# Gated cross-attention block: the feed-forward part behind the last maximum, and a new head

## The chip, the cores and the metric

The kernel runs on one core of a Trainium2 chip. The core's engines are TensorE (PE), VectorE (DVE), ScalarE (ACT) and GpSimd (POOL); SyncE (SP) only issues transfers. Each engine works off its own queue in order and waits on semaphores for the others. The metric is the device time of one execution in microseconds (us).

## The reference

```python
x = x + tanh(g_xattn[0]) * xattn(layernorm(x), ctx, ctx)        # x: 16 x 128 x 256, ctx: 16 x 128 x 64
x = x + tanh(g_ffn[0])  * ffn(layernorm(x), up_w, down_w, up_s, down_s, out_s)
# xattn: 32 query heads of width 8, 8 key/value heads (4 query heads share one)
scores = einsum('bkgsd,bktd->bkgst', q, k) / sqrt(8);  out = einsum('bkgst,bktd->bkgsd', softmax(scores), v)
# ffn: weights are the signs of up_w (1024 x 256) and down_w (256 x 1024)
hidden = relu(einsum('bsd,hd->bsh', x, sign(up_w)) * up_s)
out = einsum('bsh,dh->bsd', hidden, sign(down_w)) * down_s * out_s
```

All of it is float32.

## The kernel before, in words

**Attention.** There are 16 batches `b` of 128 tokens, and 8 units `c` per batch, one for each key/value head with its 4 query heads. Queries are stacked as a high and a low half-precision part (`QS`), transposed by SP's transfers (`stacked`, for batches 2 and up; by PE's `stack` for batches 0 and 1) into `QT`. `scores(u)` multiplies a unit into one of four PSUM slots (halves of `PSA` and `PSB`). `maxima(u)` on DVE takes the row maxima. On POOL, `shift_halves(b, hf)` turns four units' maxima into a high and a low part (`MS`, `MP`), PE transposes them (`shift_back`), DVE copies them out (`shift_out`, L773, into `MT`), and SP writes them into four rows of `QT` (`shifts`, L240), so that `shifted(b, c)`, the second multiplication, gives transposed scores with the maximum subtracted already. ACT takes the exponential (L592), PE sums with the values (`sums`, L976), ACT copies `PO` out (L596), PE transposes it back (`queries_back`, L984), DVE divides (`normalise`, L780 and L784) and POOL adds to `X` (`add_attention`, L350).

**Order of the work.** Each engine's order is written out by hand as a loop over batches `t` and slots `c`. At slot (t, c) DVE does the maximum of unit 8(t+1)+c+3 and PE the scores of unit 8(t+1)+c+7; the shift of a batch's units 4 to 7 is copied out at (t, 1), that of the next batch's units 0 to 3 at (t, 5). POOL does, in each `t`: shift chain of the first half of batch t+1, layer norm and high part of the queries of batch t+4, shift chain of the second half, `add_attention(t-2)`, low part of the queries (`low_queries`, L316). Four times a root (`inverse_roots`, L311) gives the scales for a group of batches: DVE's `aggregates` (with the add L666) precede it, DVE's `offsets` (L672) wait for it.

**Feed-forward.** Four groups of four batches, 8 hidden units each, so 32 units `g`. Per group DVE takes statistics (`norm_batch`, L706; `aggregate_group`, with the add L715), POOL the root (`root_group`, L373), DVE the offsets (`offsets_group`, L721); `apply_batch` gives `XN`, which is split into `XH` (high, low) and transposed by SP (`tokens`) into `XT`. Per unit PE does `up(g)` (L1021), ACT `hidden` (two passes, L554 and L563: full and half precision), DVE `hidden_low` (L738), PE `down(g)` (L1038), two units later. Before the change group 0 is prepared during batches 7 to 12, and its units stand between the attention steps of batches 14 and 15; in that part ACT does one pass per unit (`first_hidden`) and DVE the other (`first_low`).

## Time and profile before

| | us |
|---|---|
| median of 3 runs (lowest, highest) | 209.68 (209.29, 212.36) |
| the profiled execution | 211.87 |
| its span, first to last instruction | 210.1 |
| PE busy | 173.1 (82%) |
| DVE busy | 160.3 (76%) |
| ACT busy | 139.1 (66%) |
| POOL busy | 102.8 (49%) |

Busy shares are averages over the whole span. The view by windows gives them for a stretch, and with them the clock that was granted to PE, as a share of 2.4 GHz; 0.5 is 1.2 GHz. A view in order of time gives start, duration and, in brackets, how long the engine stood idle before an instruction and who ended that.

### The profile page before, as it was taken

Reading aid. Unit: us, or ns where it says so; the run is one execution under the profiler, and the core shown is the slowest. Engines: PE = TensorE matmul, PEld = TensorE weight load, DVE = VectorE, ACT = ScalarE, POOL = GpSimd, SP = SyncE. Lnnn points to the kernel's source line nnn. Section 1 sums busy time; section 2 is a strip of 40 time slices with the busy share of each in tenths; the row PEclk is TensorE's granted clock in tenths of the full one; section 3 lists DMA queues with packets and bytes.
Section 4 is the critical chain, followed back from the end, with each engine's and each line's share of the span. In section 5 each row is a group of like instructions: output and inputs, shape, how many; then the busy total and the mean of one; then the engine's idle time right before and its main releaser. Section 6 shows DMA issues by size and latency. Waiting matters only on the chain.

```text
span 210.1 us, 4191 instructions
## 1 busy us (share of the span) xinstructions
PE 173.1 (82%) x1441; PEld 94.3 (45%) x1441; DVE 160.3 (76%) x356; ACT 139.1 (66%) x247; POOL 102.8 (49%) x209
## 2 busy tenths in 40 slices
PE   3837699599598897987999976989959899999990
PEld 3616345344334443442444431244525566566660
DVE  7595997969699996898999991685482794955644
ACT  2976156568568788366898773578634869877650
POOL 5696976748967898497885940311013002000000
PEclk9985557979969999699999995799996999999998
DMA  5995547838846954228395864200040051080302
GB/s 109 259 355 206 101 62 144 96 63 153 105 90 116 129 107 76 53 58 103 63 95 103 81 139 91 40 15 3 0 100 3 0 145 55 3 170 29 101 3 100
DMA packets 59061, 19.55 MB, mean 93 GB/s; under 512 B 53536, under 2 KB 58784, under 8 KB 59040
## 3 DMA queue, kind: packets, MB, share of 16 engines
q1 hardware_dynamic: 57280, 19.01, 46.2%
q10 hardware_dynamic: 1760, 0.27, 0.9%
q8 instruction: 12, 0.20, 0.4%
q14 instruction: 9, 0.07, 0.1%
HBM read 4.86 MB, written 2.10 MB: 33 GB/s over the span
## 4 chain that ended last, share of the span: by engine, by line
PE 40%; DVE 21%; POOL 12%; ACT 11%; issue 6%; DMA 6%; SPq 2%; ACTq 0%; POOLq 0%; DVEq 0%
PE PO L976 9%; DVE NM L766 7%; PE PSA L1021 5%; PE PT L962 5%; DMA QT<-MT 4%; POOL QS L316 3%; PE PT L1038 3%; DVE HP L738 3%; PE PSB L1038 3%; PE PX L984 3%; ACT HP L563 3%; PE PSA L948 3%; ACT HF L554 3%; PE PSB L948 2%; ACT P L592 2%
## 5 line engine op out<-in xcount | busy, mean ns | idle before, releaser
L592 ACT ACTIVATE P<-PT 128x512 f32<-128x512 f32 x128 | 70.4, 596 | 33.4 <-PE PT L962 31.8
L962 PE MATMUL PT<-QT,KTA 64*128 64x512 f16 x128 | 45.1, 416 | 9.5 <-DMA QT<-MT 4.2
L766 DVE TENSOR_REDUCE NM<-PSA 128x4 f32<-128x512 f32 x64 | 43.0, 672 | 0.0
L766 DVE TENSOR_REDUCE NM<-PSB 128x4 f32<-128x512 f32 x64 | 41.0, 671 | 0.3 <-PE PSB L948 0.2
L976 PE MATMUL PO<-P,VA 128*32 128x512 f32 x256 | 38.4, 674 | 0.8 <-ACT OS L596 0.6
L738 DVE TENSOR_TENSOR HP<-HF,HP 128x512 f16<-128x512 f32 x32 | 22.0, 690 | 19.1 <-ACT HP L563 18.9
L948 PE MATMUL PSA<-KTA,QT 64*128 64x128 bf16 x256 | 26.4, 232 | 6.0 <-DVE NM L766 5.8
L948 PE MATMUL PSB<-KTA,QT 64*128 64x128 bf16 x256 | 27.3, 235 | 2.0 <-DVE NM L766 1.9
L962 PEld LDWEIGHTS PT<-QT,KTA 64*128 64x128 bf16 x128 | 12.1, 97 | 37.3 <-ACT P L592 15.3
L316 POOL TENSOR_TENSOR QS<-Q,QS 128x768 f16<-128x768 f32 (+1 forms) x17 | 27.2, 1603 | 2.0 <-ACT QS L530 1.9
L1021 PE MATMUL PSA<-XT,UT 128*128 128x512 f16 x80 | 22.0, 400 | 1.8 <-DMA UT<-SU 1.8
L350 POOL TENSOR_TENSOR X<-X,AO 128x128 f32<-128x128 f32 x32 | 13.9, 456 | 17.6 <-DVE AO L784 17.6
L361 POOL TENSOR_SCALAR MS<-NM 128x16 f32<-128x16 f32 x32 | 8.6, 268 | 25.4 <-PE PX L997 23.8
L948 PEld LDWEIGHTS PSA<-KTA,QT 64*128 64x128 f16 x256 | 16.0, 99 | 9.1 <-issue 7.3
L948 PEld LDWEIGHTS PSB<-KTA,QT 64*128 64x128 f16 x256 | 17.0, 100 | 4.7 <-DVE NM L766 4.5
L1038 PE MATMUL PSB<-DT,HP 128*128 128x256 f16 x128 | 17.4, 281 | 0.5 <-DVE HP L738 0.5
L1038 PE MATMUL PT<-DT,HP 128*128 128x256 f16 x128 | 16.4, 273 | 1.3 <-DVE HP L738 1.1
L1038 PEld LDWEIGHTS PSB<-DT,HP 128*128 128x128 f16 x128 | 12.4, 101 | 6.2 <-issue 1.7
L1038 PEld LDWEIGHTS PT<-DT,HP 128*128 128x128 f16 x128 | 12.3, 98 | 6.5 <-DVE HP L738 2.5
L596 ACT COPY OS<-PO 128x512 f32<-128x512 f32 x16 | 9.4, 585 | 7.9 <-PE PO L976 7.8
L984 PE MATMUL PX<-IDF,OS 128*128 128x128 f32 x64 | 11.0, 296 | 3.3 <-DVE AO L784 2.6
L373 POOL TENSOR_TENSOR RS<-VE,HALF 128x4 f32<-128x4 f32 x4 | 4.5, 1120 | 17.1 <-DVE VE L715 17.1
(104 smaller groups left out, 253.7 us busy)
## 6 DMA issues: line engine op xcount, KB each, us to landing
out<-X SPq DMA_DIRECT2D x8, 256.0 KB, 2.3
X<-in_x SPq DMA_DIRECT2D x3, 512.0 KB, 10.6
UW<-in_L_ffn_up_weight SPq DMA_DIRECT2D x1, 1024.0 KB, 10.1
DW<-in_L_ffn_down_weight SPq DMA_DIRECT2D x1, 1024.0 KB, 9.9
QT<-MT SPq DMA_DIRECT2D x32, 8.0 KB
QT<-QS SPq DMA_TRANSPOSE x28, 3.1
CTX<-in_ctx SPq DMA_DIRECT2D x1, 384.0 KB, 5.6
X<-in_x SPq DMA_DIRECT2D x1, 384.0 KB, 6.8
```

Source lines behind the costliest of these rows:

```text
L316: nc.gpsimd.tensor_tensor(QS[b % 2][:, rows, 1, 0:ONE].rearrange("p h (r d) -> p h r d", d=D), Q[b % 2][:, rows, :].rearrange("p h (o d) - ...
L350: last = nc.gpsimd.tensor_tensor(xs, xs, AO[b % 2][:, :, :, s, :].rearrange("p g c d -> p c g d"), ALU.add)
L592: nc.scalar.activation(P[t % 2][:, c, :], PT_[c % 2][:, :], ACT.Exp, scale=SCALE).then_inc(exp_done, 1)
L596: nc.scalar.copy(OS[(t - 1) % 2][:, :], PO[:, :]).then_inc(os_ready, 1)
L738: nc.vector.tensor_tensor(HP[g % 4][:, 1, :], HF[g % 2][:, :], HP[g % 4][:, 0, :], ALU.subtract).then_inc(hl_ready, 1)
L766: nc.vector.tensor_reduce(NM[b % 2][:, c // 4, c % 2, c // 2 % 2, :], PSU[u % 4].rearrange("p (g t) -> p g t", g=G), AX.X, ALU.max, negate ...
L948: last = nc.tensor.matmul(PSU[u % 4][:, g * 128:(g + 1) * 128], QT[b % 4][rows, c // 2, g * 128:(g + 1) * 128], KTA[rows, b, c // 2 * 128: ...
L962: nc.tensor.matmul(PT_[c % 2][:, :], KTA[rows, b, c // 2 * 128:c // 2 * 128 + 128], QT[b % 4][rows, c // 2, :], start=True, stop=True).the ...
L976: last = nc.tensor.matmul(PO[32 * c:32 * c + 32, :], VA[:, b, j * 32:j * 32 + 32], P[b % 2][:, j, :], start=hf == 0, stop=hf == 1)
L984: last = nc.tensor.transpose(PX[:, g * 128:(g + 1) * 128], OS[b % 2][:, g * 128:(g + 1) * 128], IDF[:, :])
L1021: last = nc.tensor.matmul(UB[up_bank(g)], UT[:, k, c, :], XT[n % 2][:, p, :, c, :], start=(p == 0 and c == 0), stop=(p == 1 and c == FC - 1))
L1038: last = nc.tensor.matmul(YB[n % 2][i // 2][:, i % 2 * E:i % 2 * E + E], HP[g % 4][:, p, i * 128:(i + 1) * 128], DT[:, :, k, :], start=(k ...
```

## The change

Head: the low parts of the queries of batches 0 and 1 are taken on DVE; POOL does its first two roots and the fill of `VA` ahead of the rest of the keys; the first shift chain and its transpose (into a region of `PO` for batch 0, `shift_bank`) come before the query transposes of batch 1; ten transposes of the constant `IDF` into `PT_[0]` stand on PE behind the units of slots c >= 5 of t = -2 and c >= 1 of t = -1. Adds of a constant after the aggregates, and the scale `UN`, are written as `scalar_tensor_tensor`, which reads `MV` twice (or the new constant `CUP`).

Middle: roots and offsets, key transposes and the signs of the weights stand in other slots; the statistics, root and split of group 0 leave it.

Tail: all of group 0 and 1's statistics, factors, applications (on DVE in place of ACT) and splits follow DVE's last maximum; unit 0 stands on PE in slot 6 of the last batch, unit 1 behind its last slot, and the others after the attention.

```diff
-            return g % 2 if g < 8 else (g - 6) % 4
+            return g % 4
+        def shift_bank(b):
+            return MBANK[0][0:32, 768:896] if b == 0 else MBANK[1][0:32, 0:128]
...
@ SP, after the shift of the second half of batch t
                 if t == B - 3:
-                    up_signs(0)
-                    tokens(0, 0)
+                    up_signs(1)
                 if t == B - 2:
-                    up_signs(1)
-                    down_signs(0)
+                    down_signs(1)
...
@ SP, after the shift of the first half of batch t+1
+                if t == B - 4:
+                    up_signs(0)
                 if t == B - 3:
-                    tokens(0, 1)
-                if t == B - 2:
-                    down_signs(1)
-                if 0 <= t <= 5:
-                    keys(t + 2)
+                    down_signs(0)
+                if t in (0, 2, 3, 4, 5, 6):
+                    keys(2 if t == 0 else t + 1)
-            for p in range(2):
-                tokens(1, p)
+            for n in range(2):
+                for p in range(2):
+                    tokens(n, p)
...
@ POOL
             inverse_roots(0)
-            for r in range(2):
-                pool.wait_ge(hi_ready, r + 1)
-                low_queries(0, slice(16 * r, 16 * r + 16))
             nc.gpsimd.memset(va[1][:, :, :, 0:16], 0.0).then_inc(v_ready, 1)
+            nc.gpsimd.memset(va[1][:, :, :, 17 + D:32], 0.0).then_inc(v_ready, 1)
+            inverse_roots(1)
             rest_of_keys()
-            inverse_roots(1)
-            nc.gpsimd.memset(va[1][:, :, :, 17 + D:32], 0.0).then_inc(v_ready, 1)
+            shift_halves(0, 0)
+            low_queries(2)
             low_keys()
-            pool.wait_ge(hi_ready, halves_of(1))
-            low_queries(1, slice(0, QH))
+            shift_halves(0, 1)
...
+                if t == B - 2:
+                    root_group(0)
                 if has(t, 4):
                     layer_norm(t + 4, 1 if t + 4 < GB else (t + 4) // GB + 1)
                     high_queries(t + 4)
+                if t in (2, 6):
+                    inverse_roots(3 + t // 6)
...
-                if t in (3, 7):
-                    inverse_roots(3 + t // 7)
-                if t == B - 7:
-                    root_group(0)
-                if t == B - 4:
-                    high_group(0)
-                    low_group(0)
...
@ ACT
-                    if (t, c) in ((6, 5), (7, 5), (B - 3, 5), (B - 2, 1)):
-                        sign(1, {6: 0, 7: 1, B - 3: 2, B - 2: 3}[t])
-                    if (t, c) in ((10, 5), (11, 1), (11, 5), (12, 1)):
-                        apply_batch(0, {(10, 5): 0, (11, 1): 1, (11, 5): 2, (12, 1): 3}[(t, c)])
+                    if 2 <= t <= 9 and c == 5:
+                        sign((t - 2) // 4, (t - 2) % 4)
...
@ DVE
-                nc.vector.tensor_scalar(VE1[:, STAT[n]], MV1[:, STAT[n], 1], EPS, None, ALU.add).then_inc(ve_ready, 1)
+                nc.vector.scalar_tensor_tensor(VE1[:, STAT[n]], MV1[:, STAT[n], 1], EPS, MV1[:, STAT[n], 1], ALU.add,
+                                               ALU.max).then_inc(ve_ready, 1)
...
+                if n:
+                    dve.wait_ge(xl_ready, n)
+                dve.wait_ge(nb2_ready, n + 1)
+                nc.vector.tensor_scalar(XN[:, i, :], X[:, b, :], RS2[:, b:b + 1], NB2[:, b:b + 1], ALU.mult,
+                                        ALU.add).then_inc(xn_ready, 1)
...
+            for r in range(2):
+                low_queries(0, slice(16 * r, 16 * r + 16), r + 1)
...
-                    if (t, c) == (4, 0):
-                        offsets(3)
-                    if (t, c) == (8, 0):
-                        offsets(4)
+                    if (t, c) in ((3, 4), (7, 4)):
+                        offsets(3 + t // 7)
...
@ PE
+                    if (t, c) == (B - 1, 6):
+                        up(0)
+                    if (t, c) == (B - 1, 7):
+                        pe.wait_ge(ao_ready, B - 2)
+                        queries_back(B - 2)
+                    if t == -2 and c >= 5 or t == -1 and c >= 1:
+                        warm(PT_[0], 1)
+            up(1)
+            sums(B - 1, 1)
+            down(0)
+            pe.wait_ge(ao_ready, B - 1)
+            queries_back(B - 1)
+            up(2)
+            down(1)
+            up(3)
+            for g in range(4, NG * HK + 2):
                 if g < NG * HK:
                     up(g)
                 down(g - 2)
```

DVE in the head, from the maximum of unit 2 to that of unit 6, before (lines of the kernel before) and now (lines of the changed kernel: L743 is the maximum, L621 the low part of the queries, L750 the shift copy, L800 the copy of batch 1's first transposes, L657 the largest scale):

```order
L766 TENSOR_REDUCE NM<-PSB 128x4 x2
L683 TENSOR_REDUCE uma<-PO 1x1
L766 TENSOR_REDUCE NM<-PSA 128x4
L644 COPY KP<-KP 128x96x32
L766 TENSOR_REDUCE NM<-PSA 128x4
L766 TENSOR_REDUCE NM<-PSB 128x4
L826 COPY QT<-PT 128x1024
```

```order
L743 TENSOR_REDUCE NM<-PSB 128x4 x2
L621 TENSOR_TENSOR QS<-Q,QS 128x32x24
L750 COPY MT<-PO 32x128
L743 TENSOR_REDUCE NM<-PSA 128x4
L800 COPY QT<-PT 128x1024
L743 TENSOR_REDUCE NM<-PSA 128x4
L657 TENSOR_REDUCE uma<-PO 1x1
```

Batch 1's low part and the first shift copy now stand on DVE behind the maximum of unit 3, and the copy of the transposes two maxima earlier.

DVE behind the last maximum and the normalisation of batch 12, before and now; L773 and L750 are the copies of batch 15's shifts, L745 and L738 work on hidden units, L680 is a statistics pass of the feed-forward part, L705 an application, L713 and L720 the split:

```order
L745 TENSOR_SCALAR HF<-PSA,UN 128x512
L738 TENSOR_TENSOR HP<-HF,HP 128x512
L706 BN_STATS ST<-X 128x6 x2
L773 COPY MT<-PX 32x128
L745 TENSOR_SCALAR HF<-PSA,UN 128x512
L738 TENSOR_TENSOR HP<-HF,HP 128x512
L706 BN_STATS ST<-X 128x6 x2
```

```order
L680 BN_STATS ST<-X 128x6 x2
L750 COPY MT<-PX 32x128
L680 BN_STATS ST<-X 128x6 x2
L687 BN_AGGR MV<-ST 128x2 x4
L689 SCALAR_TENSOR_TENSOR VE<-MV 128x4
L667 RECIPROCAL umr<-umg 128x1
L669 SCALAR_TENSOR_TENSOR UN<-US,umr,CUP 128x8
L672 TENSOR_SCALAR fac<-umg,TF 128x1
L675 TENSOR_SCALAR CS<-DS,OSC,fac 128x256
L680 BN_STATS ST<-X 128x6 x2
L696 SCALAR_TENSOR_TENSOR NB<-MV,RS 128x4
L705 TENSOR_SCALAR XN<-X,RS,NB 128x256 x4
```

Work on unit 0 stood here; now group 0's statistics, factors and applications do, and the copy of batch 15's second shift follows them.

PE at the end of the attention part, before (L962 is the second multiplication, L976 the sums, L984 the back-transpose, L1021 an up, L1038 a down) and now (L953 is the second multiplication, L967 the sums, L975 the back-transpose, L1007 an up, L1024 a down):

```order
L976 MATMUL PO<-P,VA 32x512 x4
L1021 MATMUL PSA<-XT,UT 128x512 x4
L962 MATMUL PT<-QT,KTA 128x512
L1038 MATMUL PSB<-DT,HP 128x256 x8
L962 MATMUL PT<-QT,KTA 128x512
L1038 MATMUL PSB<-DT,HP 128x256 x8
L1021 MATMUL PSA<-XT,UT 128x512 x4
L1038 MATMUL PSB<-DT,HP 128x256 x8
L984 MATMUL PX<-IDF,OS 128x128 x4
L976 MATMUL PO<-P,VA 32x512 x4
```

```order
L967 MATMUL PO<-P,VA 32x512 x4
L953 MATMUL PT<-QT,KTA 128x512
L1007 MATMUL PSA<-XT,UT 128x512 x4
L953 MATMUL PT<-QT,KTA 128x512
L975 MATMUL PX<-IDF,OS 128x128 x4
L1007 MATMUL PSA<-XT,UT 128x512 x4
L967 MATMUL PO<-P,VA 32x512 x4
L1024 MATMUL PSB<-DT,HP 128x256 x8
L975 MATMUL PX<-IDF,OS 128x128 x4
L1007 MATMUL PO<-XT,UT 128x512 x4
```

Eight ups and six downs stood among the attention steps of the last two batches and right behind them before; now two ups do, and the first down follows the last sums.

## Rows read from the trace of the kernel before

**Rows 1.** Windows: us, busy (instructions) per engine, granted clock, transfers' share, GB/s.

```profile
11.15:26.33 15.18, 9.14 (x71) 5.95 (x71) 13.04 (x31) 7.90 (x12) 12.68 (x17) 0.59 0.70 213
26.33:123.81 97.48, 84.26 (x849) 41.72 (x846) 87.09 (x200) 72.07 (x135) 74.64 (x163) 0.91 0.62 96
123.81:157.47 33.66, 27.47 (x159) 11.34 (x160) 19.99 (x48) 19.42 (x35) 4.91 (x13) 0.90 0.24 48
157.47:205.16 47.69, 45.89 (x305) 29.91 (x303) 30.25 (x54) 33.69 (x56) 3.56 (x5) 0.97 0.23 56
```

**Rows 2.** DVE's groups, 26.33 to 123.81: count | busy, mean ns | idle, releaser.

```profile
L766 DVE TENSOR_REDUCE NM<-PSA 128x4 f32<-128x512 f32 x57 | 38.3, 672 | 0.0
...
L773 DVE COPY MT<-PX 32x128 f16<-32x128 f16 x28 | 5.8, 206 | 4.7 <-PE PX L997 4.5
...
L784 DVE TENSOR_TENSOR AO<-PX,RC 128x256 f32<-128x256 f32 x12 | 5.1, 425 | 0.4
...
L780 DVE RECIPROCAL RC<-PX 128x32 f32<-128x32 f32 x12 | 4.1, 340 | 0.6 <-PE PX L984 0.6
...
L706 DVE BATCH_NORM_STATS2 ST<-X 128x6 f32<-128x256 f32 x4 | 1.6, 408 | 0.0
...
L715 DVE TENSOR_SCALAR VE<-MV 128x4 f32<-128x4 f32 x1 | 0.8, 755 | 0.0
...
L672 DVE SCALAR_TENSOR_TENSOR NB<-MV,RS 128x4 f32<-128x4 f32 x3 | 0.5, 156 | 4.1 <-POOL RS L311 4.1
...
L701 DVE TENSOR_SCALAR CS<-DS,OSC,fac 128x256 f32<-128x256 f32 x1 | 0.4, 413 | 0.0
```

**Rows 3.** PE in order of time, hidden units of groups 1 and 2.

```profile
167.86 1.05 PE L1038 MATMUL PT<-DT,HP 128*128 128x256 f16 x8 [0.80 <-DVE HP L738]
...
183.33 1.03 PE L1021 MATMUL PX<-XT,UT 128*128 128x512 f16 x4
...
185.07 1.03 PE L1021 MATMUL PSA<-XT,UT 128*128 128x512 f16 x4
```

**Rows 4.** DVE and POOL in order of time, the head.

```profile
10.50 0.74 DVE L666 TENSOR_SCALAR VE<-MV 128x3 f32<-128x3 f32 x1
...
23.70 1.51 DVE L666 TENSOR_SCALAR VE<-MV 128x4 f32<-128x4 f32 x1
...
23.55 1.64 POOL L316 TENSOR_TENSOR QS<-Q,QS 128x768 f16<-128x768 f32 x1
```

**Rows 5.** DVE in order of time, split of group 1.

```profile
151.65 0.69 DVE L728 CAST XH<-XN 128x1024 f16<-128x1024 f32 x1 [0.28 <-ACT XN L499]
152.37 1.23 DVE L734 TENSOR_TENSOR XH<-XN,XH 128x1024 f16<-128x1024 f32 x1
```

**Rows 6.** DVE's groups, 11.15 to 26.33.

```profile
L826 DVE COPY QT<-PT 128x1024 f16<-128x1024 f16 x1 | 0.7, 692 | 1.4 <-PE PT L926 1.4
```

**Rows 7.** POOL in order of time, first instruction of a batch's shift chain.

```profile
100.17 0.26 POOL L361 TENSOR_SCALAR MS<-NM 128x16 f32<-128x16 f32 x1
...
112.18 0.25 POOL L361 TENSOR_SCALAR MS<-NM 128x16 f32<-128x16 f32 x1
```

**Rows 8.** DVE and POOL in order of time, one pair that overlaps.

```profile
132.32 0.69 DVE L738 TENSOR_TENSOR HP<-HF,HP 128x512 f16<-128x512 f32 x1
...
132.41 0.71 POOL L361 TENSOR_SCALAR MS<-NM 128x16 f32<-128x16 f32 x1 [7.94 <-PE PX L997]
```

**Rows 9.** PE in order of time, the transposes that open the program.

```profile
3.19 3.25 PE L918 MATMUL PX<-IDF 128*128 128x128 f32 x14 [3.19 <-DVE IDB L628]
```

**Rows 10.** The chain that ended last, in order of time: start, us, what.

```profile
36.72 4.12 DMA QT<-MT
...
71.06 2.27 DMA QT<-MT
```

**Rows 11.** The page's costliest groups: POOL's roots of the feed-forward part.

```profile
L373 POOL TENSOR_TENSOR RS<-VE,HALF 128x4 f32<-128x4 f32 x4 | 4.5, 1120 | 17.1 <-DVE VE L715 17.1
```

**Rows 12.** Transfers by line: count, median us from issue to landing.

```profile
XT<-XH SPq DMA_TRANSPOSE x8, 2.9
```

More of the change, by code:

```diff
@@ L802, in _ @@
             aggregates(1)
-            for t in range(-2, B + 1):
+            for t in range(-2, B):
                 for c in range(NC):
@@ L847, in _ @@
+                    if t == B - 2 and c == 6:
+                        norm_batch(2)
+                        norm_batch(3)
                         aggregate_group(0)
-                    if (t, c) == (10, 2):
+                    if t == B - 2 and c == 7:
+                        output_factors()
+                        for b in range(GB, GB + 2):
+                            norm_batch(b)
                         offsets_group(0)
-                    if (t, c) == (12, 2):
-                        output_factors()
@@ L1052, in _ @@
             pe.wait_ge(k_out[0], 1)
-            for t in range(-2, B + 1):
+            for t in range(-2, B):
                 for c in range(NC):
@@ L1075, in _ @@
                             sums(t - 1, 1)
-                        if has(t, 1):
+                        if t >= 0 and has(t, 1):
                             shift_back(t + 1, 0)
```

318 lines of the change are left out of this document (145 added, 173 removed).

## Prediction

> **What bounds the kernel now.** I read the busy shares in four stretches first [rows 1], cut where VectorE (DVE) starts its first maximum, where it copies out the last shift of batch 0, where it does that for batch 14, and where TensorE (PE) starts hidden unit 8. The reader should see three regimes. In the head (11.15 to 26.33) DVE is busy 13.04 of 15.18 us, and PE's granted clock averages 0.59. In the middle, fourteen batches long, DVE is busy 87.09 of 97.48 us and nothing else is above 84.26: maxima pace the kernel, at 0.672 us each [rows 2]. Behind the last maxima, DVE is busy 19.99 of 33.66 us and PE 27.47, while two attention batches and eight hidden units are interleaved; then PE alone sets the pace (45.89 of 47.69), with one unit per 1.74 us [rows 3].
>
> Next I read what ended DVE's waits in the middle [rows 2]. Of 97.48 - 87.09 = 10.39 us idle, 4.1 us stand before L672, which waits for GpSimd's (POOL's) root; 4.7 before the shift copies L773, for PE; about 1.0 before the normalisation. The groups' own sums exceed 87.09 by a ninth, since successive instructions overlap, so I charge a DVE instruction in a row at nine tenths of its mean: a maximum 0.60, a statistics pass 0.37, a normalisation (L780 and L784) 0.69.
>
> The sum below is made against the profiled execution, 211.87 us, of which 210.1 are its span. The runs' median, 209.68, is 2.19 lower.
>
> **The head: 26.33 becomes 24.3.** The low parts of the first queries move from POOL to DVE. POOL needs 1.64 for a whole batch undisturbed [rows 4]; DVE, at the rate of L734 (1.23 us for 1024 columns, [rows 5]), needs some 0.86 for 768 columns. That brings batch 0's transposes, taken by halves, forward by (1.64 - 0.86) / 2 = 0.39 us. The add before the root, L666, took 0.74 and 1.51 us: the second starts 0.15 us into a POOL instruction of 1.64 and ends with it [rows 4]. In its new form, with MV read a second time, I take it at some 0.17, like the offsets L672 of the same form (mean 156 ns, [rows 2]), where POOL is idle, as it is for batches 1 to 3 in the new order: 0.57 less. So the first maximum starts near 11.15 - 0.39 - 0.57 = 10.2.
> From there to the last shift copy of batch 0 both orders do the same thirteen maxima. DVE's 13.04 us of work grows by 0.86 (batch 1's low part) and loses about 1.3 of L666's stall: 12.6. Idle before was 2.14, of it 1.4 before the copy L826 [rows 6], whose transposes waited for batch 1's low part on POOL. New waits are two: the offsets for POOL's root (0.4), and the first shift copy, which must now follow POOL's small shift chain. That chain cannot start beside the low part on DVE: while L738, an instruction with two SBUF inputs, ran from 132.32 to 133.01, POOL's MS took 0.71 instead of the 0.25 of [rows 7], and ended just after it [rows 8]. I charge 1.0. Together 10.2 + 12.6 + 1.4 = 24.2, and 24.3 with the one memset added. Bounds: 23.3 without the new waits, 26.3 if nothing is won.
> The ten constant transposes go to PE, which idles 6 of the 15 us here; by the fourteen that open the program (3.25 us, [rows 9]) they are 0.23 each, 2.3 us in all, beside DVE's 14. If they hold the clock up, that wins more of PE's time than they take; in the sum both are zero.
>
> **The middle: 97.48 becomes 87.1.** The offsets now stand half a batch earlier on DVE, but the roots that they wait for a batch and more earlier on POOL (inside batch 2 and 6, before the second shift chain, where they stood at the end of 3 and 7). The 4.1 us of waits go. Out of this stretch go four statistics passes (1.6), the stalled add L715 (0.8), the output factor L701 (0.4) and small ones beside them (an estimate of 0.7): 87.09 becomes 83.6. Of the other 6.3 us of idle I keep 3.5, somewhat over half: waits for PE that follow a root stall should go with it; those behind a late shift transfer should stay (4.12 us in one case against 2.27 in another, [rows 10]). Bounds: 1.9 and 6.3 kept.
> What comes next is POOL. Its two consecutive batches from 100.17 to 112.18 have no idle time: 6.0 a batch [rows 7]. Twelve of them and two roots of 1.1 [rows 11] give 74.2 from about 25.3; the copy that ends the stretch came 11.6 us behind the MS at 112.18, less the factors (0.4 and some 0.5 around it): 110.2, against 24.3 + 87.1 = 111.4. So POOL is an equal bound, and nothing below 110 is to be had. ScalarE (ACT, 72.07 busy) has room for the signs that move into it. The key transposes on SP's queue are one batch later for i above 2, still before their use.
>
> **The tail: 86.3 becomes 78.9** (from the copy at 123.81 to the end of the span). All counted from that copy, on DVE: three maxima, a normalisation, two statistics and the copy of batch 15's first shift end at 3.6; two statistics, four aggregates and the add at 5.0. POOL's root takes 1.1, and **batch 15's second shift chain is queued behind it** on POOL (three instructions of about 0.25, to 6.9); DVE meanwhile does the factors and two statistics, then offsets and four applications, moved here from ACT, at the 0.37 of L701 [rows 2]: 7.7, and the copy 7.9. The shift lands 2.3 us later, 10.2. DVE splits group 0 (L728 and L734 at nine tenths, 1.7 us, [rows 5]): 9.6; its transposes on SP behind the last shift land some 2.9 later [rows 12], at 12.5, which is where PE, with batch 15 done up to its seventh scores, wants them. DVE goes on: batches 6 to 11's statistics, two aggregations, normalisation 13, offsets, four applications, group 1's split: 17.2, low part of unit 0 17.8. **So DVE, not PE, ends the attention part**, and PE's first down starts at 17.9, with two ups done. Down, back-transpose and three more units of 0.87: 22.0. Then 28 ups and 30 downs at 0.87 (half of 185.07 - 183.33, [rows 3]) are 50.4, and the waits for the outputs on DVE, 0.80 and less in each group [rows 3], 1.6: 74.0. From the last matmul to the end of the span it is 210.1 - 205.16 = 4.9.
> The gain is that two batches without units cost 18 us to the first free unit, where two batches with eight units cost 33.66, and eight units alone are 8 x 1.74 = 13.9. Bounds: 77 with the applications at half the price, 81 if PE falls to half clock once in its idle stretch before batch 15's second half.
> UT and DT's transposes are issued a batch earlier on SP, each ahead of a shift, like the query transposes that stood there until batch 12; they cost what those cost.
>
> **Sum:** 24.3 + 87.1 + 78.9 = 190.3 of span, 192.1 with the 1.77 around it. Less the 2.19 by which the median is lower it would be 189.9; waits that a sum cannot see only add, so I forecast **191.0**. A change below 2% (4.2 us) cannot be told from none here.
>
> **Rivals.**
> *The add still waits.* With MV read twice it too is an instruction with two SBUF inputs, like L738 in [rows 8], and could wait for POOL as L666 did, at 23.70 by 1.3 us. Three such adds stand in DVE's chain: up to 3.9, some 1.5 on average: 192.5. The Trainium skill (SBUF — State Buffer, "SBUF: two separate sides") says so: VectorE with two SBUF inputs and GpSimd lock the shared port pair for a whole instruction. By that rule the new form buys nothing against a long POOL instruction; that POOL waited in [rows 8] agrees with one direction of it, no row shows the other.
> *The clock stays low.* The transposes may not hold PE's clock in the head; then they are only more work for it. At full clock PE's 9.14 us of the head [rows 1] would be 9.14 x 0.59 = 5.4; if the 3.7 between, half hidden beside DVE now, fall on the path whole: 194.7.
> *The middle gives nothing.* POOL's 6.0 a batch with roots between leaves it no slack; freed DVE time could come back as waits for shift copies. The middle keeps its 97.48: 192.1 + 10.4 = 202.5 in the profiled sum, 200.3 beside the median. Against it: POOL was busy only 74.64 of 97.48.
> *Slower.* The last two batches are paced not by PE but by the round from maximum to shift, transfer, score and exponential, so they take their 33.66 us without units too, and all 32 units follow, 62 half-steps at 0.87. The tail is then 33.7 + 53.9 + 1.6 + 4.9 = 94.1. With the middle won that is 207, still no slower; with the middle lost it is 217, slower. It decides from the point at which PE's first down starts later than 42 us behind the copy of batch 14. Against it: DVE was idle 13.7 us there, mostly waiting for units.
> *No change:* the waits come back in the middle and in the tail alike, and only the head's 2.0 stays: 209.9, or 207.7 beside the median.
>
> **Numbers.** Forecast as worked (186 to 195) 0.60, the add waits 0.13, the clock 0.11, the middle gives nothing 0.10, no change 0.03, slower 0.03. The range takes in all but the last two and the far edge of the third: 185.5 to 201. Faster by over 2% (below 205.5) are the first four, a little reduced for the edge: 0.92; within 2% 0.05; slower 0.03.
>
> **What would show it.** In the changed profile: the last shift copy of batch 0 on DVE near 24.3, and PE's clock above 0.9 in the head; no wait of 2 us before the offsets; the batch 14 copy near 111; POOL without idle time through the middle; PE's first down 18 us behind that copy, and then units at 1.74 us without a break. I am wrong if DVE idles over 8 us in the middle, if batch 14's copy comes later than 118, or if PE waits longer than 24 us for its first down.

## The result: 0.951 of the time before, some half of the gain forecast

The changed kernel takes 200.61 us (median of four runs, 200.01 to 201.02) beside 211.02 for the kernel before on the same chip (209.29 to 212.87): a ratio of 0.951, with a 95% interval from 0.943 to 0.959. The profiled execution took 200.28, its span 198.5, so 1.78 lie around it. The forecast was 191.0 in a range from 185.5 to 201.0. The direction held. So did the range, but by luck: 200.61 lies 0.4 us inside its upper edge and outside the 186 to 195 that the forecast as worked was given. It is close to the 200.3 of the rival in which the middle gives nothing, and the middle gave 7.9 us. Of the 19.8 us that the sum takes off the span, 11.6 came.

The page of the changed kernel has DVE at 82% of the span, PE at 85%, POOL at 49%. The windows are cut at the same events as before [rows 1], except that the last cut is now PE's first down projection: first maximum 10.85, second shift copy of batch 0 at 27.89, of batch 14 at 117.44, first down 135.76, last matmul 193.60.

```profile
10.85:27.89 17.04, 13.80 (x81) 8.27 (x81) 14.26 (x31) 8.12 (x14) 12.28 (x15) 0.57 0.64 195
27.89:117.44 89.55, 78.31 (x846) 39.81 (x846) 84.25 (x187) 70.42 (x131) 71.12 (x159) 0.95 0.67 107
117.44:135.76 18.32, 14.16 (x83) 4.51 (x83) 17.72 (x57) 12.01 (x23) 6.62 (x13) 0.91 0.28 54
135.76:193.60 57.84, 55.60 (x380) 36.45 (x380) 35.64 (x63) 42.61 (x71) 3.14 (x5) 1.00 0.22 53
```

Three things are to be seen. The head got longer: batch 0's copy stands at 27.89, not 26.33, and PE's clock there is 0.57 (0.59 before). The middle is 7.9 us shorter, of which 2.8 is DVE's work (87.09 to 84.25) and 5.1 its idle time (10.39 to 5.30). The tail, from batch 14's copy to the end of the span, is 81.1 instead of 86.3. In sum -7.93 - 5.23 + 1.56 = -11.6, the difference of the two spans (210.1 and 198.5).

Across runs the times of one kernel differ by 1 us and more, so the experiments are read by these cuts, in us:

| kernel | first maximum | to batch 0's copy | to batch 14's copy | to first down | to last matmul | span | median us |
|---|---|---|---|---|---|---|---|
| forecast | 10.2 | 14.1 | 87.1 | 17.9 | 56.1 | 190.3 | 191.0 |
| the change | 10.85 | 17.04 | 89.55 | 18.32 | 57.8 | 198.5 | 200.61 |
| e1 no transposes | 11.89 | 16.60 | 90.52 | 18.31 | 57.7 | 200.0 | 199.38 |
| e2 keys after offsets | 11.89 | 15.38 | 89.17 | 18.30 | 57.8 | 197.4 | 199.40 |
| e3 memsets later | 10.80 | 17.04 | 87.26 | 18.31 | 57.7 | 196.0 | 199.13 |
| e4 filled gap | 11.27 | 17.04 | 87.72 | 18.32 | 57.7 | 197.0 | 199.50 |
| e5 head combined | 11.14 | 15.28 | 87.63 | 18.32 | 57.8 | 195.1 | 198.12 |
| e6 dense transposes | 11.19 | 16.11 | 87.78 | 18.49 | 58.0 | 196.5 | 197.70 |
| e7 roots back | 10.94 | 17.04 | 92.43 | 18.32 | 57.7 | 201.4 | 203.64 |
| e8 statistics early | 11.65 | 17.05 | 87.87 | 18.43 | 56.6 | 196.6 | 199.06 |
| e10 best | 10.40 | 15.11 | 88.68 | 18.32 | 56.3 | 193.7 | 195.96 |
| e11, two inputs | 11.77 | 15.60 | 88.30 | 18.32 | 57.7 | 196.6 | 198.43 |
| e12, one input | 12.18 | 15.60 | 88.54 | 18.85 | 58.0 | 198.1 | 199.92 |

The experiments ran on three other chips, with medians of the kernel before of 210.06 (e1 to e4), 209.45 (e5 to e8) and 210.12 (e9 to e12). e1's profiled execution (201.76 us) is the longest of its four, one execution of e3 took 298.59, and e9's profiled one took 234.85 at a mean granted clock of 0.65 over its span of 233.0 us, so of e9 only the head is read.

**The head in order of time** (start, us, what; in brackets the idle time before and who ended it), for DVE, POOL and PE:

```profile
5.40 1.34 DVE L772 CAST KP<-KR 128x256 bf16<-128x256 f32 x1
...
10.77 0.16 DVE L639 SCALAR_TENSOR_TENSOR VE<-MV 128x3 f32<-128x3 f32 x1
...
11.98 1.58 DVE L646 SCALAR_TENSOR_TENSOR NB<-MV,RS 128x3 f32<-128x3 f32 x1 [0.38 <-POOL RS L313]
...
15.37 0.96 DVE L621 TENSOR_TENSOR QS<-Q,QS 128x768 f16<-128x768 f32 x1
17.40 0.21 DVE L750 COPY MT<-PO 32x128 f16<-32x128 f16 x1 [1.07 <-PE PO L986]
...
22.17 0.16 DVE L662 TENSOR_SCALAR umg<-PO 128x1 f32<-128x1 f32 x1 [1.13 <-PE PO L1056]
...
5.24 0.95 POOL L401 MEMSET VA<- 128x1024 f32 x1
6.12 0.47 POOL L402 MEMSET VA<- 128x448 f32 x1
...
11.91 1.64 POOL L386 TENSOR_TENSOR KR<-CTX,KP 128x768 f32<-128x768 f32 x1
...
15.45 1.00 POOL L368 TENSOR_SCALAR MS<-NM 128x16 f32<-128x16 f32 x1 [1.90 <-DVE NM L743]
...
14.22 0.60 PE L939 MATMUL PSA<-KTA,QT 64*128 64x128 bf16 x4 [1.90 <-DVE NM L743]
```

Three instructions end with one of the other engine, or within 0.15 us behind it. The cast (0.29 before) lies beside the two memsets, which now stand ahead of the second root. The offsets (0.16 elsewhere) end at 13.56 with the remainder of the keys (13.55), which POOL issues right behind the root that they wait for; PE then waits 1.90 us for the next maximum. MS (0.25 alone) ends just behind the low part on DVE, as in [rows 8]. The add L639 itself takes 0.16 at 10.77: nothing of POOL's is beside it.

DVE is idle 2.78 us between the first maximum and batch 0's second copy. Its four waits are 0.38 for the root, 1.07 for the first shift, 0.16 for batch 1's query transposes (at 18.37) and 1.13 at 22.17, where PE spreads the largest scale over the partitions. The kernel before had the last one too, at 0.67:

```profile
5.33 0.29 DVE L795 CAST KP<-KR 128x256 bf16<-128x256 f32 x1
...
8.57 0.69 DVE L798 COPY QT<-PSB 128x1024 f16<-128x1024 f16 x1 [2.03 <-PE PSB L926]
...
20.01 0.16 DVE L688 TENSOR_SCALAR umg<-PO 128x1 f32<-128x1 f32 x1 [0.67 <-PE PO L1069]
```

**PE's clock** in windows of the changed kernel:

```profile
12.00:14.00 2.00, 0.33 (x3) 0.13 (x1) 2.00 (x2) 0.40 (x1) 1.55 (x1) 0.80 1.09 348
14.00:16.00 2.00, 1.78 (x11) 1.05 (x11) 1.99 (x4) 1.97 (x5) 0.55 (x1) 0.50 1.12 365
...
34.00:44.00 10.00, 7.03 (x86) 3.79 (x83) 8.80 (x23) 7.14 (x14) 7.04 (x17) 1.00 0.76 105
44.00:47.00 3.00, 3.00 (x24) 1.20 (x20) 1.55 (x4) 1.69 (x4) 1.55 (x4) 0.50 0.14 26
```

It falls to half (1.2 GHz) in PE's idle stretch before 14.22, is back near 33.5, and falls again from 44 to 47, behind this wait for a shift. Batch 3, in which that lies, takes 8.14 us (the others of the middle 6.0 to 6.8):

```profile
42.24 0.39 PE L953 MATMUL PT<-QT,KTA 64*128 64x512 f16 x1 [2.05 <-DMA QT<-MT]
...
46.34 0.21 DVE L750 COPY MT<-PX 32x128 f16<-32x128 f16 x1 [1.45 <-PE PX L986]
```

Experiment e11 below has nearly the same wait in the same batch, and its clock stays at 1.00 behind it:

```profile
41.66 0.39 PE L953 MATMUL PT<-QT,KTA 64*128 64x512 f16 x1 [1.91 <-DMA QT<-MT]
...
44.00:47.00 3.00, 2.79 (x38) 1.21 (x30) 2.59 (x7) 2.55 (x6) 2.50 (x7) 1.00 0.08 17
```

There the batch takes 6.93 us, so some 1.2 of the 8.14 go with the clock. Why it fell behind one of these waits and not behind the other no run shows.

**DVE's groups in the middle** (count | busy, mean ns | idle before, releaser), beside [rows 2]:

```profile
L750 DVE COPY MT<-PX 32x128 f16<-32x128 f16 x28 | 5.8, 206 | 4.4 <-PE PX L986 3.7
...
L646 DVE SCALAR_TENSOR_TENSOR NB<-MV,RS 128x4 f32<-128x4 f32 x3 | 0.9, 299 | 0.0
```

The 4.1 us before the offsets are gone; the shift copies still wait 4.4.

**The units** in order of time, on POOL, DVE and PE:

```profile
151.13 1.40 POOL L380 TENSOR_TENSOR RS<-VE,HALF 128x4 f32<-128x4 f32 x1 [11.53 <-DVE VE L689]
...
152.56 0.16 DVE L696 SCALAR_TENSOR_TENSOR NB<-MV,RS 128x4 f32<-128x4 f32 x1 [0.91 <-POOL RS L380]
...
156.64 1.05 PE L1024 MATMUL PT<-DT,HP 128*128 128x256 f16 x8 [1.29 <-DVE HP L724]
```

The last group's root delays the offsets on DVE just ahead of four output instructions, and PE waits 1.29 us.

### The profile page after: what moved, and what is told of

Read it like the earlier page. It is cut to its first block, busy times and chain, and to the rows that moved or that the text cites. A ratio compares the mean times of both kernels' runs of the same rounds, so it can differ in the third digit from the quotient of the medians.

```text
span 198.5 us, 4195 instructions
## 1 busy us (share of the span) xinstructions
PE 167.7 (85%) x1451; PEld 94.2 (47%) x1451; DVE 163.2 (82%) x364; ACT 138.9 (70%) x245; POOL 97.2 (49%) x204
## 4 chain that ended last, share of the span: by engine, by line
PE 41%; DVE 25%; issue 10%; ACT 8%; DMA 7%; SPq 5%; POOL 2%; POOLq 1%; ACTq 0%
PE PO L967 11%; DMA QT<-MT 7%; PE PT L953 6%; DVE NM L743 6%; ACT P L561 4%; PE PT L1024 4%; PE PSA L1007 4%; PE PX L975 3%; PE PSA L939 3%; DVE X L738 3%; DVE YS L730 3%; DVE HP L724 2%; PE PSB L939 2%; PE PSB L1024 2%; SPq L229 2%
## 5 line engine op out<-in xcount | busy, mean ns | idle before, releaser
L561 ACT ACTIVATE P<-PT 128x512 f32<-128x512 f32 x128 | 69.9, 596 | 25.5 <-PE PT L953 24.3
L953 PE MATMUL PT<-QT,KTA 64*128 64x512 f16 x128 | 43.0, 402 | 10.0 <-ACT P L561 5.3
L743 DVE TENSOR_REDUCE NM<-PSA 128x4 f32<-128x512 f32 x64 | 43.0, 672 | 0.0
L743 DVE TENSOR_REDUCE NM<-PSB 128x4 f32<-128x512 f32 x64 | 41.0, 670 | 0.4 <-PE PSB L939 0.3
L967 PE MATMUL PO<-P,VA 128*32 128x512 f32 x256 | 36.7, 647 | 2.2 <-ACT OS L565 2.2
L953 PEld LDWEIGHTS PT<-QT,KTA 64*128 64x128 bf16 x128 | 11.8, 95 | 38.6 <-ACT P L561 16.4
L939 PE MATMUL PSA<-KTA,QT 64*128 64x128 bf16 x256 | 26.5, 230 | 3.8 <-DVE NM L743 3.7
L939 PE MATMUL PSB<-KTA,QT 64*128 64x128 bf16 x256 | 26.6, 231 | 0.0
L320 POOL TENSOR_TENSOR QS<-Q,QS 128x768 f16<-128x768 f32 x14 | 23.7, 1694 | 0.1
L1024 PE MATMUL PT<-DT,HP 128*128 128x256 f16 x128 | 16.5, 273 | 1.8 <-DVE HP L724 1.6
L1024 PE MATMUL PSB<-DT,HP 128*128 128x256 f16 x128 | 16.6, 273 | 0.8 <-DVE HP L724 0.7
L357 POOL TENSOR_TENSOR X<-X,AO 128x128 f32<-128x128 f32 x32 | 14.1, 463 | 5.0 <-DVE AO L761 5.0
L1007 PE MATMUL PSA<-XT,UT 128*128 128x512 f16 x64 | 16.4, 379 | 0.0
L1024 PEld LDWEIGHTS PT<-DT,HP 128*128 128x128 f16 x128 | 12.2, 98 | 7.3 <-DVE HP L724 3.9
L1024 PEld LDWEIGHTS PSB<-DT,HP 128*128 128x128 f16 x128 | 12.1, 98 | 7.1 <-DVE HP L724 3.4
L524 ACT ACTIVATE HF<-PSA,UN 128x512 f32<-128x512 f32 x16 | 11.0, 687 | 5.6 <-PE PSA L1007 4.4
L380 POOL TENSOR_TENSOR RS<-VE,HALF 128x4 f32<-128x4 f32 x4 | 4.7, 1171 | 19.8 <-DVE VE L689 19.8
L565 ACT COPY OS<-PO 128x512 f32<-128x512 f32 x15 | 8.8, 586 | 5.0 <-PE PO L967 5.0
```

The costliest lines, as they stand in the source:

```text
L320: nc.gpsimd.tensor_tensor(QS[b % 2][:, rows, 1, 0:ONE].rearrange("p h (r d) -> p h r d", d=D), Q[b % 2][:, rows, :].rearrange("p h (o d) - ...
L357: last = nc.gpsimd.tensor_tensor(xs, xs, AO[b % 2][:, :, :, s, :].rearrange("p g c d -> p c g d"), ALU.add)
L524: nc.scalar.activation(HF[g % 2][:, :], UB[up_bank(g)], ACT.Relu, scale=UN[:, k:k + 1]).then_inc(hf_ready, 1)
L561: nc.scalar.activation(P[t % 2][:, c, :], PT_[c % 2][:, :], ACT.Exp, scale=SCALE).then_inc(exp_done, 1)
L743: nc.vector.tensor_reduce(NM[b % 2][:, c // 4, c % 2, c // 2 % 2, :], PSU[u % 4].rearrange("p (g t) -> p g t", g=G), AX.X, ALU.max, negate ...
L939: last = nc.tensor.matmul(PSU[u % 4][:, g * 128:(g + 1) * 128], QT[b % 4][rows, c // 2, g * 128:(g + 1) * 128], KTA[rows, b, c // 2 * 128: ...
```

## The experiments

My theory was that the head's miss is made of waits between POOL and DVE, that PE's clock falls because of them, and that the other terms held. The rivals: the ten transposes themselves, PE at half clock as the pace of the head, and a middle paced by POOL.

**e1: without the transposes.**

```diff
-                    if t == -2 and c >= 5 or t == -1 and c >= 1:
-                        warm(PT_[0], 1)
```

> The ten constant transposes are left out, all else as in the change. Theory (they are work at half clock): between the first maximum (10.85) and the copy of batch 0's last shift (27.89) PE was busy 13.80 of 17.04 us at a mean clock of 0.57, and nine transposes of 0.47 stand there; without them PE has 4.3 us less to do, DVE's 14.26 us of work and its waits are left, so the copy comes 1.0 to 2.0 us earlier (25.9 to 26.9) and the whole is 199.0 (198.3 to 199.7). Rival 1 (they hold or bring back the clock): the clock then stays at half for longer than now (until 33.5), the stretch to 34 grows, and the whole is 201.5 to 204. Rival 2 (they fill time that PE waits for DVE anyway): 200.6, no change, the copy within 0.3 us of 27.89.

First maximum to batch 0's copy is 16.60 instead of 17.04, but the next batch is 6.81 instead of 6.44, as the clock is back only near 36. They cost 0.4 in one place and give 0.4 in the next: nearest the second rival, no difference. (The copy itself stands at 28.49, because the first maximum came 1.04 later; see the last section.)

**e2: the keys behind the offsets.**

```diff
             inverse_roots(1)
+            pool.wait_ge(nb_ready, 2)
             rest_of_keys()
```

> POOL's remainder of the keys (KR, 1.64 us) waits until DVE has written the offsets of batches 1 to 3. Theory (the offsets, with two SBUF inputs, were held up by KR): the offsets take 0.16 us instead of 1.58, ScalarE's application for batch 1 starts near 12.3 instead of 13.60, and PE's wait of 1.90 us before 14.22 shrinks to about 0.6. With the clock falling as before the copy of batch 0's last shift comes 0.5 to 1.4 us earlier and the whole is 199.6 (199.2 to 200.1). If that wait was also what dropped PE's clock, PE keeps 2.4 GHz to at least 20, its 13.8 us in the stretch become about 9, DVE sets the pace, the copy comes near 24.5 and the whole is 197 (196 to 198). Rival (the offsets were slow for POOL's root, not for KR, or PE at half clock sets the pace of the head whatever DVE does): offsets still over 1 us, or the copy within 0.3 us of 27.89; 200.6.

```profile
12.78 0.16 DVE L647 SCALAR_TENSOR_TENSOR NB<-MV,RS 128x3 f32<-128x3 f32 x1
...
16.45 0.29 PE L987 MATMUL PO<-IDH,MP 128*32 128x128 f16 x1 [1.24 <-POOL MP L373]
```

The offsets take 0.16, and the stretch is 15.38: 1.66 less. The clock is the half of the theory that failed: it held to 15.8, then fell in the next idle stretch, before the shift's transpose, whose chain on POOL the low part on DVE holds up.

**e3: the memsets behind the low parts.**

```diff
             inverse_roots(0)
+            pool.wait_ge(lo_first, 2)
             nc.gpsimd.memset(va[1][:, :, :, 0:16], 0.0).then_inc(v_ready, 1)
```

> POOL's two memsets of the second half of VA wait until DVE has written batch 0's low parts, as they stood behind the low parts before. Theory (a POOL memset holds up a DVE cast between SBUF tensors): the cast of the middle keys takes 0.29 us again instead of 1.34, the first maximum starts near 10.2 instead of 10.85, and, if PE at half clock does not eat it up, the whole is 200.0 (199.7 to 200.3). Rival (the cast was slow for another reason, such as ScalarE beside it): it still takes over 1 us, first maximum at 10.85, 200.6.

```profile
5.40 0.28 DVE L773 CAST KP<-KR 128x256 bf16<-128x256 f32 x1
...
6.66 1.03 PE L902 MATMUL PO<-IDB,KP 128*128 128x128 bf16 x8 [0.23 <-DVE KP L617]
```

The cast is free (0.28), and PE starts 1.06 earlier; yet the first maximum came at 10.80, since PE's first transposes ran slower (1.03 for eight, 0.62 in the profile of the change). The mechanism is shown, its gain not by this run: of the five kernels with this edit only e10 has an early first maximum, at 10.40.

**e4: the gap filled.**

```diff
-                        warm(PT_[0], 1)
+                        warm(PT_[0], 7 if t == -2 and c == 5 else 1)
```

> Six further constant transposes behind the one of the first unit, so that PE has work in its wait between 12.33 and 14.22, with nothing else changed. Theory (the clock fell because PE stood idle there): the granted clock stays at 1.00 through 14, units and transposes of the head take half their time, the copy of batch 0's last shift comes 2 to 3.5 us earlier and the whole is 197.8 (197 to 199). Rival (the clock falls for another reason, or at the next wait): still 0.50 from 14, the transposes delay the next scores by up to 1.0 us, and the whole is 200.6 to 201.8.

```profile
13.00:14.00 1.00, 0.40 (x4) 0.16 (x2) 1.00 (x2) 0.00 (x0) 0.97 (x1) 0.66 1.09 347
```

The clock fell in that window all the same, with PE busy 0.40 of it, and the stretch stayed at 17.04. The rival, without the delay that it foresaw. It does not follow that idle time has no part in the fall: PE had also waited 1.79 us for the first maximum, before 12.10, which this edit leaves. Nor does the clock fall as soon as PE stands still: in e1 it was at 1.00 through a wait of 1.91 that ended at 15.02, and fell near 16. What drops it in the head stays open.

**e5: the three edits of the head together.** e2 and e3, and on PE

```diff
-                        shift_back(0, 0)
                         stack(1, 0, QBANK1[0])
                         pe.wait_ge(qt_ready[1], 1)
                         stack(1, 1, QBANK1[1])
+                        shift_back(0, 0)
```

> Three edits of the head together: the remainder of the keys behind the offsets, the memsets behind the low parts of batch 0, and batch 1's query transposes ahead of the first shift's transpose on TensorE (the shift's copy on VectorE moves behind the copy of the transposed queries), so that PE no longer waits 1.24 us for the shift chain that the low part on VectorE holds up. Theory (the head's miss is these three waits, and each also lets PE fall idle): from the first maximum to the copy of batch 0's last shift 17.04 us become 14.1 if PE keeps 2.4 GHz, and 14.8 if it falls to half as before; first maximum at 10.2 to 10.8. Whole 196.5 (195.5 to 198). Rival (at half clock PE's 13.8 us of work set the pace of the head, whatever it waits for): the stretch stays at 15.4 or more, as with the first edit alone; whole 198.5.

```profile
9.73 1.08 DVE L633 BATCH_NORM_STATS2 ST<-X 128x6 f32<-128x256 f32 x3 [0.79 <-DMA X<-in_x]
```

The stretch is 15.28, as with the first edit alone (15.38): the rival's number. The third edit bought nothing: DVE's wait for the first shift fell from 1.07 to 0.38, that for batch 1's transposes rose from 0.16 to 0.68. The clock fell again near 13.4. Whether PE at half clock is what sets the pace, as the rival has it, is tried in e6. With the cast and PE out of the way the statistics waited 0.79 us for the tokens of batches 1 to 3, and the first maximum came at 11.14: the load is next in line there.

**e6: dense transposes.** e5 with two per unit, four behind the fourth unit and four ahead of batch 1's query transposes.

```diff
-                    if t == -2 and c >= 5 or t == -1 and c >= 1:
-                        warm(PT_[0], 1)
+                    if t == -2 and c >= 4 or t == -1 and c >= 1:
+                        warm(PT_[0], 4 if t == -2 and c == 4 else 2)
...
+                        warm(PT_[0], 4)
                         stack(1, 0, QBANK1[0])
```

> The combined head with two constant transposes per unit instead of one, four behind the fourth unit and four ahead of batch 1's query transposes, so that PE has next to no idle time from the first scores on. Theory (PE's clock falls because one transpose per unit leaves it idle too long): the granted clock stays at 1.00 from 12 to 33, each unit and its transposes take 0.9 us, DVE sets the pace, and first maximum to copy of batch 0's last shift is 13.0 to 14.1 us; whole 195.5 (194.5 to 196.5). Rival (the clock falls all the same): 10 further transposes at 0.47 lie on PE's path at half clock, the stretch is 18 to 20 us, whole 201 to 203.

```profile
18.00:20.00 2.00, 2.00 (x16) 1.30 (x14) 1.52 (x4) 1.05 (x2) 1.22 (x1) 0.59 0.39 150
20.00:22.00 2.00, 1.97 (x18) 1.30 (x18) 1.80 (x5) 1.20 (x2) 0.45 (x2) 1.00 0.29 59
...
26.00:28.00 2.00, 1.13 (x11) 0.73 (x10) 1.97 (x9) 1.19 (x2) 1.56 (x2) 0.62 0.00 0
```

Neither theory: the clock fell at 12.8, ahead of the dense part and behind a wait of 1.72 us for the first maximum that the edit had left, but came back at 19.6, 14 us earlier than in the change, and stayed to 26.5, after PE had waited 0.70 us for a maximum. At 2.4 GHz the eight units between batch 0's two copies take 8.13 us, in e5 at 1.2 GHz 8.87. So the half clock costs these units at most 0.7 us (0.2 of it is a copy of keys on DVE, 0.95 here and 1.14 in e5), because DVE covers the rest, and the transposes that bring the clock back cost more ahead of it (16.11 in all against 15.28).

**e7: the roots back.**

```diff
-                if t in (2, 6):
-                    inverse_roots(3 + t // 6)
...
+                if t in (3, 7):
+                    inverse_roots(3 + t // 7)
...
-                    if (t, c) in ((3, 4), (7, 4)):
+                    if (t, c) in ((4, 0), (8, 0)):
```

> The change with POOL's roots of batches 8 to 15 and VectorE's offsets put back where they stood before (roots at the end of batches 3 and 7, offsets at the first unit of 4 and 8). Theory (their new places are what took the 4.1 us of waits out of the middle): VectorE waits 1.5 to 2.2 us before each of the two offsets again, and from batch 0's last shift copy to batch 14's it is 3.0 to 4.5 us longer than in the change under the same clock (87.3 to 89.6 there): 91 to 93; whole 203.5 (202 to 205). Rival (the middle is paced by POOL or by PE, and waits for the roots are made up behind): 87.3 to 89.6, whole 200.6.

DVE's waits in the middle of this kernel (us in all, times, longest):

```profile
DVE NB L646 <- POOL RS L313: 4.3, 2, 2.3
```

92.43 us in the middle, against 87.3 to 89.2 in the nine kernels with the new places whose clock did not fall there; the whole 203.64, where 203.5 was expected. The theory: the new places are worth 3 to 5 us. That price is not DVE's wait alone, as PE's clock fell to half for some 3 us behind each of the two waits:

```profile
58.00:61.00 3.00, 3.00 (x25) 1.07 (x19) 2.82 (x7) 2.19 (x5) 1.74 (x6) 0.50 0.31 59
85.00:88.00 3.00, 3.00 (x25) 1.11 (x26) 2.43 (x7) 1.84 (x4) 0.83 (x4) 0.50 0.46 87
```

**e8: the last group's statistics earlier.**

```diff
-                if g == 7:
-                    for b in range(3 * GB, B):
+                if g in (3, 4):
+                    for b in range(3 * GB + 2 * (g - 3), 3 * GB + 2 * (g - 3) + 2):
                         norm_batch(b)
+                if g == 4:
                     aggregate_group(3)
```

> The statistics and aggregates of batches 12 to 15 on VectorE stand behind hidden units 3 and 4 instead of 7. Theory (PE's waits of 1.29 and about 0.24 us near 156 come from the last root, 1.40 us, which VectorE and then ScalarE wait for just before the first outputs): these waits go, at most 0.5 us comes back near unit 4 where VectorE gets 2.0 us more work and has 1.44 idle; from PE's first down to its last matmul 57.8 us become 56.6 (56.3 to 57.1); whole 199.3. Rival (the waits are those of VectorE's outputs, 2.7 us of work before unit 9's low part, as in the other groups): 57.8, no change.

PE's waits from its first down on, in e8:

```profile
PE PT L1025 <- DVE HP L724: 0.3, 1, 0.3
PE PSB L1025 <- DVE HP L724: 0.2, 1, 0.2
```

and in the change:

```profile
PE PT L1024 <- DVE HP L724: 1.6, 2, 1.3
PE PSB L1024 <- DVE HP L724: 0.7, 2, 0.4
```

56.6 us instead of 57.8, as expected. The wait came from the place of the last statistics and their root, not from the outputs. e8 moves both, so it does not part the root's 1.40 us from the statistics' work ahead of it.

**e9 and e10: everything that won.** e10 is e5 with e8's edit. e9 is e10 without the transposes, with the split of group 1 behind both normalisations:

```diff
-                        if c == 7:
-                            high_group(1)
-                            low_group(1)
...
             normalise(B - 1)
+            high_group(1)
+            low_group(1)
```

> The combined head and the early statistics of the last group, without any of the ten constant transposes, and with the split of group 1 on VectorE moved behind the low parts of hidden units 0 and 1. Theory (in the mended head the transposes are nothing but PE work at half clock): from the first maximum to the copy of batch 0's last shift 14.6 us (14.2 to 15.0) against 15.28 with them. Theory on the tail (VectorE ends the attention part): the 1.9 us of the split no longer stand ahead of unit 0's low part, which ScalarE's two activations release 0.35 us earlier; first down 17.9 us behind batch 14's second copy instead of 18.3, and PE's own work, which ends 0.45 us before it, allows no more. Rival (PE, not VectorE, ends the attention part): 18.3. Rival on the head (without them the clock comes back later): the stretch as in theory, but batch 0's copy to batch 14's takes 89.5 to 90.5 instead of 87.7. Whole 196.5 (195.5 to 198).

> The combined head with the ten transposes kept and the early statistics of the last group. Theory: the parts add, 15.3 us from first maximum to the copy of batch 0's last shift, 87.7 to batch 14's, 18.3 to PE's first down, 56.6 to the last matmul: 2.9 us less than the change under the same clock in the middle, whole 196.9 (196 to 198), and not above the kernel without the transposes by less than 0.3. Rival (they bring the clock back sooner, which the kernel without them loses in the middle): this one is the faster of the two by 1 to 2 us.

e10 takes 195.96 us (six runs, 195.39 to 197.59), 0.945 of before (0.939 to 0.951). All six lie below the change's four (on another chip), and its profiled span is 4.8 shorter: 2.4 in the head, 0.9 in the middle, 1.5 in the units. The intervals of the two ratios overlap. The parts add nearly as forecast (15.11, 88.68, 18.32 and 56.3), and the whole lies just under the forecast 196 to 198. e9's head is 15.13 us without transposes, e10's 15.11 with them, so 14.6 was not reached; but e9's PE had a clock of 0.65 and less from 9.3 on, e10's 1.00 until 14.6, and the pair does not price the transposes. e1 does. The other five runs of e9, 196.04 to 198.10, are not separable from e10. Whether DVE alone ends the attention part (the late split) stays open, since e9's tail can't be read.

**e11 and e12: which add waits.** The remainder of the keys ahead of the root, so that it lies beside the add, in the new form (variances read twice) and in the old (one input, a constant).

```diff
-            inverse_roots(1)
             rest_of_keys()
+            inverse_roots(1)
```

> POOL's remainder of the keys (1.64 us) stands ahead of the root for batches 1 to 3, so that it runs while VectorE makes their add, in the change's form with two SBUF inputs (the variances twice). Theory (a VectorE instruction with two SBUF inputs waits for the POOL instruction under way): the remainder runs from about 10.2 to 11.8, the add starts near 10.8 and takes 1.0 us or more instead of 0.16; the first maximum starts 0.8 to 1.1 us later than 10.85 to 11.9 (by how the first transposes ran), and the offsets take 0.16. Rival (the new form of the add is what frees it from POOL): 0.16 to 0.2.

> As the run before, with the add in its old form (one SBUF input and a constant). Theory 1 (any VectorE instruction between SBUF tensors in a fast form waits for POOL, one input or two; the old add took 1.51 us beside a low part of 1.64): the add takes 1.0 us or more, as in the other form. Theory 2 (only two inputs wait): 0.16, and the first maximum is not delayed.

e11, the add on DVE and the keys on POOL:

```profile
10.77 1.08 DVE L639 SCALAR_TENSOR_TENSOR VE<-MV 128x3 f32<-128x3 f32 x1
...
10.19 1.64 POOL L386 TENSOR_TENSOR KR<-CTX,KP 128x768 f32<-128x768 f32 x1 [3.60 <-ACT KP L467]
```

e12:

```profile
11.56 0.70 DVE L639 TENSOR_SCALAR VE<-MV 128x3 f32<-128x3 f32 x1
...
10.60 1.64 POOL L386 TENSOR_TENSOR KR<-CTX,KP 128x768 f32<-128x768 f32 x1 [4.02 <-ACT KP L467]
```

Both adds end with POOL's instruction (11.85 and 11.83; 12.26 and 12.24). e12's is shorter than the 1.0 expected only because it starts later into the keys. The form buys nothing; the place does. In both the offsets are free (0.16), and the stretch behind is 15.60: with e2 three kernels without that one wait stand at 15.4 to 15.6, and five with it (the change, e3, e4, e7, e8) at 17.0.

## Why the prediction was right in direction and half right in size

The span came out 8.2 us above the sum of 190.3: 0.65 up to the first maximum, 2.9 in the rest of the head, 2.45 in the middle, 0.4 up to the first down, 1.7 in the units.

- **Head, first maximum at 10.2: missed by 0.65.** The add gave its 0.58. But the transposes did not come forward: the copy that follows them (8.57 before) stands at 8.85, because the memsets that the change moves forward on POOL, costed at nothing, lie beside the cast and hold it 1.05 us. With the cast freed that copy stands at 8.30 (e10) and 8.66 (e3), and the first maximum at 10.40 in e10, but at 10.80 to 11.19 in e3, e5, e6 and e9, where slow first transposes or late tokens took the gain. So 10.2 was a floor rather than a middle.
- **Head, 1.4 of new waits: the step that failed.** It counted the root for the offsets (0.4) and the shift chain behind the low part (1.0; MS was held 0.75, the copy waited 1.07), and both came. It did not ask what POOL issues right behind that root: the keys, which hold the offsets 1.4 us (e2, e11, e12). And it put at nothing, without a reason, a wait for PE that the kernel before has at 0.67 and the change at 1.13. With 0.16 before the copy of the transposes DVE is idle 2.78 where the sum had 1.4, and its own work, 14.26 less the 1.42, is 12.84 against 12.6: 1.42 + 1.38 + 0.24, less the 0.1 for a memset, make the 2.9. How much of the 1.13 is PE's half clock was not taken apart; in e6, at full clock there, it is 0.20.
- **Ten transposes at zero: right** (e1), though not for the reason given: at half clock one takes 0.47, not 0.23, and they did not hold the clock. The rival of the low clock was right on the clock; its price of 3.7 is not borne out in the eight units where it can be read, 0.7 at most, since DVE paces them anyway.
- **The add: right, by its place and not by its form.** The prediction took it as short where POOL is idle, which held for batches 1 to 3 and for the later ones (L639 at 27.21 and 40.38 takes 0.16 each). The new form buys nothing beside a long POOL instruction (e11, e12). The rival's mechanism was real (e11), and it struck the offsets, an instruction of the same form, which the prediction used as its example of a short one.
- **Middle, 87.1: right where the clock held.** The offsets' 4.1 us went (e7 brings 4.3 back), and DVE's work is 84.25 against 83.6. In the nine kernels with the same middle in which the clock did not fall there, it takes 87.3 to 89.2, and DVE is idle 3.1 (e4) to 4.3 us (e10), where the sum kept 3.5. In the profile of the change it is idle 5.30, with the clock's fall in batch 3 (e1 has one there too). Whether the change's other three executions had that fall is open: their mean clocks, 0.924 and 0.925, are also those of kernels without it (e8 0.927, e12 0.925). The kernel before had three such falls in its middle (near 42, 58 and 85), two of them behind waits for a root, so the new places took these out as well. **POOL as an equal bound was wrong**: it was busy 71.12 of 89.55, and batch 13, with POOL at 3.20, is as long as batch 10, with 5.41. DVE sets the pace:

```profile
86.80:92.76 5.96, 5.36 (x62) 2.82 (x62) 5.81 (x13) 5.35 (x11) 5.41 (x13) 1.00 0.81 95
...
104.69:110.66 5.97, 5.36 (x62) 2.82 (x62) 5.82 (x14) 4.83 (x10) 3.20 (x9) 1.00 0.47 91
```

- **First down 17.9 behind the copy: 18.32.** Step by step: copy of batch 15's first shift 3.6 (3.6 forecast), add done 4.9 (5.0), shift chain 7.0 (6.9), copy 8.3 (7.9), group 0 split 10.2 (9.6), unit 0's low part 18.25 (17.8). No single term was low: the applications start 0.3 later, take 1.66 for four instead of 1.48, and the split behind them 1.9 instead of 1.7. The rival that the last two batches take their 33.66 us anyway is dead. The bound of 81 for a fall of PE's clock had the wrong price: the tail came out at 81.1 with such a fall of some 3 us, but the stretch to the first down is 18.31 and 18.32 in e3 and e4, which have none. Only falls of nearly 7 us (e6, e8, e12) go with a longer one, 18.43 to 18.85.
- **Units, 56.1: 57.8.** The half-steps of 0.87 held. Of the 1.7 too many 1.2 are the last group's root and statistics just ahead of the outputs, which the sum did not have (e8); the rest is small waits. From the last matmul it was 4.9, as forecast.

Of the signs named beforehand, the waits of 2 us before the offsets were gone, PE's first down came 18 us behind batch 14's copy, and none of the three signs of being wrong showed (DVE idle 5.30, copy at 117.44, first down 18.3). The copies near 24.3 and 111, a clock above 0.9 in the head and a POOL without idle time did not come.

## What to carry to other kernels

When work moves between queues, list for every short instruction on a critical chain what the other of VectorE and GpSimd will have under way at that moment, and price the overlap at the whole rest of that instruction: here two such overlaps took 2.5 us in a head where 2 were to be won, and one added wait in the right place gave 1.7 back (e2). Ask first which engine paces a stretch before paying for another engine's clock. A late transfer can cost twice, if the clock of the engine behind it falls after the wait: a batch of 8.14 us instead of 6.93.
